# A two-layer network on one core: k norms spread by fp32r products, and the attention's work in another order

### What does this kernel compute?

```python
def _layer(x, wqkv, qs, ksc, wo, lg, lb, w1, b1, w2, b2):      # 8 heads of 64
    h = shift_token(x)
    q, k, v = jnp.split(h @ wqkv, 3, axis=-1)
    q, k, v = (to_heads(q), to_heads(k), to_heads(v))
    q = l2norm(q) * qs                      # t / max(norm(t), 1e-12)
    k = l2norm(k) * ksc
    q, k = rotary_xpos(q, k)
    o = local_attention(q, k, v)            # softmax(8 * q k^T) v, masked to a window of 64
    x = x + merge_heads(o) @ wo
    ...
```

### Which lines change?

The product that spreads the k norms of a head pair is one fp32 product before, on the norms `rr`. After, `rr` is rounded to fp32r by ScalarE (`rh`), GpSimd subtracts to get the rest (`rl`), and two fp32r products, with a fp32r copy of the selecting matrix, add up in the same bank. The buffer `lns` is gone; the logarithm is written to `r0`. And the program order of GpSimd, TensorE, ScalarE and VectorE in the attention phase is another, with the order in which the ring's banks are taken; the lists of TensorE and VectorE are shown, those of GpSimd and ScalarE change in the same manner.

```diff
         self.wqkv, self.wo = early_sb("wqkv", [D, DEPTH, 3 * INNER]), sb("wo", [128, DEPTH, 4, D])
 
...
             for c in range(4):
...
@@ -914,28 +915,28 @@
     for s in range(AFIRST, ALAST):
         g, u = divmod(s, 4)
         if u == 0:
-            put(g + 1, "q", 2)
-            put(g + 1, "q", 1)
+            put(g + 1, "q", 3)
             put(g + 1, "ss")
+            put(g, "v", 3)
         elif u == 1:
-            put(s - 2, "out")
             put(g + 1, "v", 2)
             put(g + 1, "v", 0)
+            put(g + 1, "rq")
+            put(s - 2, "out")
+            put(g + 1, "rk", 3)
+            put(g + 1, "rk", 0)
         elif u == 2:
-            put(g + 1, "rk", 3)
             put(g + 1, "rk", 1)
-            put(g + 1, "rq")
-            put(g + 1, "rk", 0)
             put(g + 1, "rk", 2)
             put(g + 2, "k", 3)
+            put(g + 2, "q", 1)
+            put(g + 2, "k", 1)
+            put(g + 2, "k", 0)
+            put(s - 1, "out")
         else:
             put(g + 2, "k", 2)
-            put(g + 2, "k", 1)
             put(g + 2, "q", 0)
-            put(s - 2, "out")
-            put(g + 2, "k", 0)
-            put(g + 1, "v", 3)
-            put(g + 2, "q", 3)
+            put(g + 2, "q", 2)
             put(g + 1, "v", 1)
     return items, blocks
...
+        rh, rl = kit.sb("rh", [128, 512], F32R), kit.sb("rl", [128, 512], F32R)
         sc8 = kit.sb("sc8", [N, 2, 4, 2, 4])
         nm, bias = kit.sb("nm", [N, 2, 2, 4]), kit.sb("bias", [N, 2, 2, 4])
...
+            def root_low(g):
+                if not 0 <= g < J:
+                    return
+                pool.wait_ge(s_rh, g + 1)
+                if g >= 1:
+                    pool.wait_ge(s_fill, last_norm(g - 1) + 1)
+                pool.tensor_tensor(rl[:, :], rr[:, :], rh[:, :], ALU.subtract).then_inc(s_rl, 1)
...
                 to = claim(item["rk", g, c])
-                pe.wait_ge(s_r, g + 1)
+                pe.wait_ge(s_rl, g + 1)
                 rows = slice(32 * c, 32 * c + 32)
-                pe.matmul(to[:, :], sel[rows, 64:192], rr[rows, :], start=True, stop=True).then_inc(s_fill, 1)
+                pe.matmul(to[:, :], r.spread[rows, :], rh[rows, :], start=True, stop=False)
+                pe.matmul(to[:, :], r.spread[rows, :], rl[rows, :], start=False, stop=True).then_inc(s_fill, 1)
...
@@ -1175,45 +1187,45 @@
             for s in range(AFIRST, ALAST):
                 g, u = divmod(s, 4)
                 if u == 0:
-                    transpose_p(s, 0)
                     output(s - 1)
-                    project("q", g + 1, 2)
-                    project("q", g + 1, 1)
+                    project("q", g + 1, 3)
                     scores(s + 2)
                     transpose_p(s, 1)
                     square_sums(g + 1)
+                    project_v(g, 3)
                 elif u == 1:
-                    out_project(s - 2)
                     project_v(g + 1, 2)
                     project_v(g + 1, 0)
+                    output(s - 1)
                     transpose_p(s, 0)
                     scores(s + 2)
+                    q_norms(g + 1)
+                    transpose_p(s, 1)
+                    out_project(s - 2)
+                    k_norms(g + 1, 3)
+                    k_norms(g + 1, 0)
                 elif u == 2:
-                    output(s - 2)
-                    k_norms(g + 1, 3)
+                    output(s - 1)
                     k_norms(g + 1, 1)
-                    transpose_p(s - 1, 1)
-                    q_norms(g + 1)
-                    k_norms(g + 1, 0)
                     k_norms(g + 1, 2)
                     transpose_p(s, 0)
                     project("k", g + 2, 3)
+                    project("q", g + 2, 1)
+                    project("k", g + 2, 1)
+                    scores(s + 2)
+                    project("k", g + 2, 0)
+                    transpose_p(s, 1)
+                    out_project(s - 1)
+                    output(s)
                 else:
+                    transpose_p(s, 0)
                     project("k", g + 2, 2)
-                    output(s - 2)
-                    scores(s + 1)
-                    project("k", g + 2, 1)
                     project("q", g + 2, 0)
-                    transpose_p(s - 1, 1)
-                    out_project(s - 2)
-                    transpose_p(s, 0)
-                    output(s - 1)
-                    project("k", g + 2, 0)
                     scores(s + 2)
                     transpose_p(s, 1)
-                    project_v(g + 1, 3)
-                    project("q", g + 2, 3)
+                    project("q", g + 2, 2)
                     project_v(g + 1, 1)
+                    transpose_p(s + 1, 0)
 
...
-                act.activation(lns[:, :], ssc[:, :], ACT.Ln, scale=float(2 ** 20)).then_inc(s_ln, 1)
-
-            def first_root(g):
-                if not 0 <= g < J:
-                    return
-                act.wait_ge(s_ln, g + 1)
                 if g >= 1:
                     act.wait_ge(s_r, g)
-                act.activation(r0[:, :], lns[:, :], ACT.Exp, scale=-0.5).then_inc(s_r0, 1)
+                act.activation(r0[:, :], ssc[:, :], ACT.Ln, scale=float(2 ** 20)).then_inc(s_ln, 1)
+
+            def first_root(g):
+                if not 0 <= g < J:
+                    return
+                act.wait_ge(s_ln, g + 1)
+                act.activation(r0[:, :], r0[:, :], ACT.Exp, scale=-0.5).then_inc(s_r0, 1)
 
             def root_squared(g):
                 if not 0 <= g < J:
                     return
                 act.wait_ge(s_r0, g + 1)
                 act.activation(r0s[:, :], r0[:, :], ACT.Square).then_inc(s_r0s, 1)
+
+            def root_high(g):
+                if not 0 <= g < J:
+                    return
+                act.wait_ge(s_r, g + 1)
+                if g >= 1:
+                    act.wait_ge(s_fill, last_norm(g - 1) + 1)
+                act.activation(rh[:, :], rr[:, :], ACT.Copy).then_inc(s_rh, 1)
 
...
-                    dve.wait_ge(s_fill, last_norm(g - 1) + 1)
+                    dve.wait_ge(s_rl, g)
+                    dve.wait_ge(s_fill, item["rq", g - 1, 0] + 1)
                 dve.scalar_tensor_tensor(out=rr[:, :], in0=nw[:, :], scalar=1.5, in1=r0[:, :],
...
@@ -1433,47 +1455,47 @@
             for s in range(AFIRST, ALAST):
                 g, u = divmod(s, 4)
                 if u == 0:
-                    residual(s - 3)
-                    rotate("k", g + 1, 0)
+                    invert(s, 0)
+                    rotate("k", g + 1, 2)
                     maxima(s + 1)
-                    keep_v(g, 3)
-                    rotate("q", g + 1, 3)
-                    keep_o(s - 1)
+                    rotate("q", g + 1, 0)
                     invert(s, 1)
-                    keep_v(g, 1)
                     rotate("q", g + 1, 2)
                 elif u == 1:
+                    keep_o(s - 2)
+                    keep_v(g, 1)
                     maxima(s + 1)
-                    rotate("q", g + 1, 1)
+                    rotate("q", g + 1, 3)
+                    floor(g + 1)
                     invert(s, 0)
                     invert(s, 1)
-                    floor(g + 1)
-                    residual(s - 2)
+                    keep_v(g, 3)
                     keep_v(g + 1, 2)
+                    correction(g + 1)
+                    root(g + 1)
+                    invert(s + 1, 0)
+                    keep_v(g + 1, 0)
+                    keep_o(s - 1)
                 elif u == 2:
-                    keep_v(g + 1, 0)
-                    correction(g + 1)
-                    invert(s, 0)
-                    root(g + 1)
+                    q_scales(g + 1)
                     maxima(s + 1)
+                    residual(s - 3)
+                    invert(s, 1)
                     scale_k(g + 1, 3)
-                    invert(s, 1)
+                    scale_k(g + 1, 0)
                     scale_k(g + 1, 1)
-                    q_scales(g + 1)
-                    scale_k(g + 1, 0)
-                    keep_o(s - 2)
                     scale_k(g + 1, 2)
+                    keep_o(s - 1)
                 else:
                     rotate("k", g + 2, 3)
-                    keep_o(s - 2)
+                    rotate("q", g + 2, 1)
                     invert(s, 0)
-                    rotate("k", g + 2, 2)
                     maxima(s + 1)
                     invert(s, 1)
                     rotate("k", g + 2, 1)
-                    rotate("q", g + 2, 0)
-                    invert(s + 1, 0)
+                    rotate("k", g + 2, 0)
                     keep_o(s - 1)
```

More of the change, by code:

```diff
@@ L151, in __init__ @@
         self.mask4, self.ident_h = sb("mask4", [N, 4 * N], BF16), sb("ident_h", [128, 128], BF16)
-        self.sel = sb("sel", [128, 192])
+        self.sel, self.spread = sb("sel", [128, 192]), sb("spread", [128, 128], F32R)
```

(73 more changed lines are left out.)

### What does the profiler show before the change?

One profiled execution on the slowest core, in us unless ns is written; L12 is line 12 of the kernel. 1 busy time (PEld: TensorE's weight loads), 2 busy tenths in 40 slices (PEclk: granted clock), 3 DMA queues, 4 the chain that ended last, 5 costly groups with the idle time before them and its releaser, 6 DMA issues. The chain is left out here.

```text
span 1283.4 us, 21337 instructions
## 1 busy us (share of the span) xinstructions
PE 983.0 (77%) x5943; PEld 692.3 (54%) x6001; DVE 853.5 (66%) x1916; ACT 604.6 (47%) x1745; POOL 639.0 (50%) x616
## 2 busy tenths in 40 slices
PE   7233203999456665789999997898799999996997
PEld 5011002999445554456666665554466666664553
DVE  6677702777544444598888874565688888873565
ACT  3221200444122222287777775333387777774332
POOL 1677765344477774366666652010466666642000
PEclk9556555999755555699999999898799999998999
DMA  9951113878221211232222220000332222210000
GB/s 269 252 166 50 48 48 96 219 249 247 93 53 53 52 52 38 70 75 67 67 67 67 67 55 2 1 0 9 87 75 67 65 67 67 67 32 1 17 25 25
DMA packets 107434, 100.30 MB, mean 78 GB/s; under 512 B 29666, under 2 KB 78028, under 8 KB 107340
## 3 DMA queue, kind: packets, MB, share of 16 engines
q1 hardware_dynamic: 99004, 82.18, 24.1%
q0 software_dynamic: 8192, 16.76, 4.6%
q10 hardware_dynamic: 144, 0.25, 0.1%
HBM read 33.94 MB, written 31.65 MB: 51 GB/s over the span
## 5 line engine op out<-in xcount | busy, mean ns | idle before, releaser
L1267 ACT ACTIVATE at_pr<-at_p_s,at_bias,at_sc 128x128 f32<-128x128 f32 x512 | 227.1, 461 | 1.6 <-DVE at_bias L1402 1.6
L1035 POOL TENSOR_TENSOR at_pr<-at_pr,at_rinv 128x512 f32<-128x512 f32 x128 | 138.9, 1086 | 160.9 <-DVE at_rinv L1410 160.7
L301 POOL DMA_INDIRECT xbuf<-ds_x1tok,ds_dest x128 | 131.4, 1027 | 74.6 <-issue 40.3
L786 POOL DMA_INDIRECT rc_rows<-obuf,r_ix x128 | 124.7, 974 | 48.4 <-issue 38.7
L1029 POOL TENSOR_TENSOR at_kT<-at_kT,at_t 128x512 f32<-128x512 f32 x64 | 82.0, 1281 | 69.3 <-DMA at_t<-at_ut 66.0
L1330 DVE TENSOR_TENSOR at_ut<-at_ring,r_tab 128x512 f32<-128x512 f32 x128 | 88.0, 688 | 35.5 <-ACT at_sq L1236 27.7
L1236 ACT ACTIVATE at_sq<-at_ring 128x512 f32<-128x512 f32 x128 | 76.6, 599 | 74.1 <-PE at_ring L1080 71.5
L1267 ACT ACTIVATION_READ_ACCUMULATOR at_pr<-at_p_s,at_bias,at_sc 128x1 f32 x512 | 107.4, 210 | 0.0
L1278 ACT ACTIVATE at_prT<-at_p_t 128x512 f32<-128x512 f32 x128 | 77.1, 602 | 60.2 <-PE at_p_o L1159 40.8
L893 ACT ACTIVATE rc_hr<-rc_p_w,r_bias 128x32 f32<-128x32 f32 x128 | 36.7, 287 | 141.6 <-PE rc_p_w L876 141.6
L876 PE MATMUL rc_p_w<-rc_hr,r_Wh 128*128 128x32 f32 x254 | 71.1, 374 | 24.7 <-ACT rc_hr L893 24.7
(11 more groups left out here) (220 smaller groups left out, 2425.6 us busy)
## 6 DMA issues: line engine op xcount, KB each, us to landing
at_t<-at_ut SPq DMA_DIRECT2D x512, 64.0 KB, 2.0
xbuf<-ds_zero SPq DMA_DIRECT2D x5, 2048.0 KB, 17.4
ex_xe<-xbuf SPq DMA_DIRECT2D x32, 320.0 KB, 3.1
obuf<-ex_oe SPq DMA_DIRECT2D x32, 320.0 KB, 2.3
ex_we<-in_L_ffn_w SPq DMA_DIRECT2D x96, 64.0 KB, 2.6
ds_xtok<-in_x SPq DMA_DIRECT2D x4, 512.0 KB, 6.2
xbuf<-ds_x1tok,ds_dest POOLq DMA_INDIRECT x128
r_xc<-in_x SPq DMA_DIRECT2D x4, 512.0 KB
```

The source lines that it names most:

```text
L301: pool.indirect_dma_start(xbuf, bass.IndirectOffsetOnAxis(ap=dest[:, b, k:k + 1], axis=0), x1tok[:, b, :], None, bounds_check=SLOTS - 1, o ...
L786: pool.indirect_dma_start(rows[:, u, k, :], None, obuf, bass.IndirectOffsetOnAxis(ap=r.ix[:, c, k:k + 1], axis=0)).then_inc(s_g[u], 16)
L1035: pool.tensor_tensor(pr[:, b % 2, j, :, :], pr[:, b % 2, j, :, :], rinv[:, b % 2, j, :, None].to_broadcast([N, 4, N]), ALU.mult).then_inc( ...
L1267: e = act.activation(pr[:, b % 2, j, c, :], p_s[half(b, j) % 3][:, 128 * c:128 * c + 128], ACT.Exp, scale=sc8[:, g % 2, u, j, c:c + 1], bi ...
```

### What were the times without the change?

| | before |
|---|---|
| time, median of 3 runs | 1283.9 us (1281.82 to 1284.12) |
| profiled execution: its time, its span | 1285.22 us, 1283.4 us |
| TensorE busy | 983.0 us (77%) |
| VectorE busy | 853.5 us (66%) |
| ScalarE busy | 604.6 us (47%) |
| GpSimd busy | 639.0 us (50%) |
| spreading products (L1118), 128 instructions for 64 products | median 692 ns each |
| span in which the attention phases lie | about 515 to 795 and 905 to 1175 us |

### What did the forecast say?

The prediction took TensorE to bound the kernel in the two attention phases. From 1283.9 us it took 24 us for shorter products, added 4 us for filling phases and nothing for the order: 1264 us, range 1247 to 1282.

### Faster or slower?

Change in run time: -0.94%.

| | before | after |
|---|---|---|
| time, median of 4 runs | 1284.01 us (1281.82 to 1286.4) | 1271.93 us (1269.84 to 1274.07) |
| ratio, 95% interval | | 0.9906 (0.9881 to 0.9930) |
| profiled execution's time, its span | 1285.22, 1283.4 us | 1274.07, 1272.1 us |
| TensorE, VectorE busy | 983.0, 853.5 us | 970.5, 863.8 us |
| ScalarE, GpSimd busy | 604.6, 639.0 us | 615.4, 659.8 us |

What follows compares the result with a forecast made beforehand.

Steps and rivals of the forecast that it cites:

- 20 us net from the products: Both attention phases: 24 us saved by shorter spreading products on TensorE, less about 4 us back while phases fill.
- That TensorE bounds the kernel, because it is busy for 59.34 of 60 us: Attention phases: TensorE sets the time, at 59.34 of 60 us against VectorE's 53.30, ScalarE's 46.89 and GpSimd's 36.16.
- That 1.1 to 1.95 us leave TensorE in a turn, likeliest 1.5: K-norm spreading: eight fp32r products replace 2.91 us of fp32 ones, saving 17 to 31 us in 16 turns, taken as 24.
- That the new order could be counted as nothing: Program order in the attention phases: it can close gaps between TensorE and VectorE or open some; counted as nothing.
- That the rounding and subtraction cost about 4 us while the phases fill, and nothing later: Norms to spreading products: way longer by about 1.8 us, hidden inside a phase but not while it fills; 2 x 1.8.
- The way to a slower kernel, TensorE waiting for the low part in each turn, 1300 us: New order: TensorE waits 2.5 us a turn for low part or bank, 40 us in all; slower by over 0.2%: 0.14.
- multiply by 16: Both attention phases: the saving of 1.5 us in a turn counted for all 16 turns, giving 24 us.

### Why the prediction came out as it did

Here a turn is the round of four sequences that recurs in an attention phase, a slot the time from the start of a TensorE instruction to the start of the next, and the banks are the three PSUM banks that the projections and the norms share. The kernel went from 1284.0 to 1271.9 us, forecast 1264. Its main cause is the new order of work, which by itself accounts for two thirds of the gain. With the new order alone, on the fp32 products, the kernel took 1276.2 us, 7.8 us less than before; the split products on top of it bring the other 4.2 us (1271.9), a rough figure, since the intervals of the two ratios (0.9922 to 0.9956 and 0.9881 to 0.9930) overlap a little. In the order of before the split products take 1320.0 us, 36 us more, so the split is a gain only with the new order.

That the time came out only 8 us above the forecast is in part luck. The forecast had 20 us net from the products and nothing from the order; the products brought 4.2 us, and the order, which was not priced, brought 7.8.

- **That TensorE bounds the kernel, because it is busy for 59.34 of 60 us**: only half true. The ends of its instructions are modelled, and small waits for banks hide under them. In the order of before, a cut of 0.65 us in TensorE's slots (one transposition of probabilities moved ahead of the second pair of spreading products) left the turn at 32.18 us, and a cut of 0.53 us (fp32r products, nothing else) took 0.39 us off it and 3.3 us off the kernel. There TensorE and VectorE, the latter busy for 53.30 of 60 us, hand each other the three banks. That the round through both sets the turn fits these two runs, but it was not shown by a run of its own. In the new order the one cut that was tried passed through whole: 0.39 us less in TensorE's slots gave 0.40 us in the turn.
- **That 1.1 to 1.95 us leave TensorE in a turn, likeliest 1.5**: the mis-sized term. The slots fell by 2.77 - 1.70 = 1.07 us and the turn by 1.03, and of this the new order alone gives 0.53 us (32.18 to 31.65). The fp32r products without rounding and subtraction took 0.39 us off the turn in the old order and 0.40 in the new one, not 1.5. The forecast took the fp32 products by their durations (2.91 us) and let half of the new ones overlap with the others; in the kernel after one pair overlaps (0.66 us) and the other takes 1.02 us. Its second product starts at 664.39 us, when VectorE, which begins to read the first pair's banks at 663.65 in steps of about 0.6, has just set one free. The Trainium skill, "FP8 and Floating Point Precision", TensorE Precision Notes, gives a true fp32 product four passes through the array; the trace before agrees roughly, with 1.05 us from the start of one fp32 product of 512 columns to the next work (665.20 to 666.25) against 0.23 us from one fp32r product to the next. But a pair of fp32 products that overlap takes 1.06 us, hardly more than one, and the two pairs of fp32r products that replace it take 0.66: that saves 0.40 us a pair.
- **That the new order could be counted as nothing**: the step that failed in substance. With it alone two thirds of the gain are there, and a recurring turn of 31.65 us instead of 32.18. The second fp32 pair takes 1.14 us in place of 1.71, as its second product no longer waits for its bank (before, its weight load waited 0.37 us for VectorE). That alone does not explain the shorter turn, as the moved transposition shows. The Trainium skill, "TensorE: Matmul & The Clock Gate", Part 3, says that products on different row groups run at the same time; the traces agree, with two fp32 products in 1.06 us where one takes 1.05, as long as no bank keeps the second one back.
- **That the rounding and subtraction cost about 4 us while the phases fill, and nothing later**: right by the trace, not settled in the time. TensorE waits for the low part 1.26 and 0.94 us in the first turns of each phase, 4.4 us in all, and never later. Without rounding and subtraction the kernel in the new order took 1269.5 us, 2.5 us less, but the intervals of the two ratios overlap.
- **The way to a slower kernel, TensorE waiting for the low part in each turn, 1300 us**: it is real, and the order is what prevents it. With the split in the order of before, TensorE waits 1.56 us for the low part in each turn, longer in the first two of a phase, and the kernel takes 1320.0 us. A turn at full clock is then 32.72 us, 0.93 more than with the same products and no longer way (31.79); a turn in which the granted clock falls is 34.25 us, 1.53 more again. In the new order other work hides the rounding and the subtraction: a transposition of probabilities and an output projection lie between the transposition of the norms, at 659.62, and the first spreading product, at 662.34 us.

The sum then: 24 us were forecast from the turns, with 4 back. From the first to the last transposition of the norms (7 turns in each phase) the traces show 5.1 + 4.3 = 9.4 us less, before the first one 2.1 + 2.1 us less and after the last one 1.3 + 1.3 us more, 11.0 us in all. Some of the new turns take 31.5 us, not 31.15, and the turns in which a phase fills gain nothing: the first turn took 30.24 us before in both phases and takes 32.25 and 31.34 after. To multiply by 16 was too much. What stays open is which of the many moves in the new order matters; moving one call of TensorE's, the likeliest one, did not do it: the kernel then took 1288.4 us.

### What carries over to other kernels?

A busy share near 100% on TensorE does not prove that it bounds the loop when its ends are modelled: take slots from start to start, and look at which waits stand on its weight loads. A cheaper instruction pays only as far as the work around it lets it start: where products share a tight ring of banks it may merely wait longer, as the second pair did, which kept its slot of 1.14 us when its products were made shorter in the new order. Before counting on a cheaper product, see whether the costly one overlaps with another already. And a change that lengthens a chain must be judged together with the order that hides it: the same split was 36 us worse in the old order and about 4 us better in the new.

### What did the hardware show that I had not expected?

With the split in the order of before, a wait of 1.56 us of TensorE, after which the work went on at once, was followed by some 3 us at the granted clock of 0.50 in the same turn; at half speed 3.2 us (673.6 to 676.8) do the work of 1.6, so the fallen clock cost about as much as the wait. The wait is not the whole reason: the same wait of 1.56 us stands in turns that kept a clock of 1.00 (998.99 to 1031.71). And with the fp32r products, the old order and no rounding, the clock fell to 0.50 at 1004.1 us, though TensorE had been busy for 7.57 of the 8 us from 996 to 1004 us and had no wait longer than 0.19 us in them:

```profile
996.00:1000.00 4.00, 3.95 (x35) 3.11 (x36) 3.53 (x8) 3.17 (x11) 2.75 (x3) 1.00 0.23 56
1000.00:1004.00 4.00, 3.62 (x30) 2.23 (x26) 3.90 (x9) 2.87 (x9) 4.00 (x4) 1.00 0.00 0
1004.10:1007.10 3.00, 3.00 (x10) 2.56 (x10) 1.39 (x3) 1.02 (x4) 2.66 (x3) 0.50 0.00 0
```

What makes it fall in one turn and not in the next stays open.

VectorE's last step of the norms became slower in every run of the new order, without any change to it. The instructions that write the norms, before and then after:

```profile
L1367 DVE SCALAR_TENSOR_TENSOR at_rr<-at_nw,at_r x16: 691/692/694, 533.8 to 1134.8; 128x512 f32<-128x512 f32 x16
```

```profile
L1389 DVE SCALAR_TENSOR_TENSOR at_rr<-at_nw,at_r x16: 691/1641/1645, 534.0 to 1123.3; 128x512 f32<-128x512 f32 x16
```

The median is 1641 ns against 692. In the turn shown, GpSimd's addition on q runs from 688.77 and takes 1.71 us instead of 1.27, and VectorE's step starts inside it:

```profile
688.77 1.71 POOL L1039 TENSOR_TENSOR at_qT<-at_qT,at_t 128x512 f32<-128x512 f32 x1
689.39 1.65 DVE L1389 SCALAR_TENSOR_TENSOR at_rr<-at_nw,at_r 128x512 f32<-128x512 f32 x1
```

In the kernel before the two engines overlap as well, but there VectorE's step starts first. It keeps its 0.69 us, and GpSimd's instruction takes 1.46 us instead of 1.05:

```profile
661.04 0.69 DVE L1367 SCALAR_TENSOR_TENSOR at_rr<-at_nw,at_r 128x512 f32<-128x512 f32 x1
661.17 1.46 POOL L1035 TENSOR_TENSOR at_pr<-at_pr,at_rinv 128x512 f32<-128x512 f32 x1 [1.25 <-DVE at_rinv L1410]
```

In both traces this step takes 0.69 us wherever it starts first and 1.64 us wherever GpSimd's instruction had started 0.62 us ahead, so an overlap alone does not make it slow. The Trainium skill, "GPSIMD Engine Reference", 1. Specifications, says that GpSimd shares its SBUF interfaces with VectorE and that they contend when VectorE's instruction has two SBUF inputs; this step has two, and the traces agree: of two instructions that overlap, the one that starts second takes longer, 1.64 us in place of 0.69 or 1.46 in place of 1.05. That these 0.95 us delay the norms for which TensorE then waits 0.31 us in the longer turns is likely from the order of the starts, and was not tried by itself.
